# A graph layer and a four-layer attention mixer on one core: PSUM operands, one moved half edge step, and another order at the beginning of the FFN

## What was changed

Three things are changed. The shifts and sums of the first three query groups keep their per-head numbers in PSUM (`per_head`, bank 6) and do one VectorE instruction of 1,280 columns instead of five of 256; the shift of the keys reads the spread maximum from PSUM (bank 7) and does one instruction for a chunk instead of one for a tile, without the copy to SBUF. The edge table has ten halves instead of 11 in the projections of layers 1 to 3 and two instead of one at FFN tile 7 there, and the attention stage has its halves at tiles 0, 3 and 6 instead of 2, 5 and 8. ScalarE takes an edge weight two attention tiles later than VectorE's half stands, and makes and turns the first two FFN rows before the last two of these; VectorE does the half of FFN tile 0 ahead of the attended rows of tile 10.

```diff
--- before.py
+++ after.py
@@ -77,13 +77,15 @@
 
     for L in range(LAYERS):
         for i in range(NT):
-            take(("a", L, i), int(i in (1, 4, 6, 8, 11, 13, 15, 18, 20, 22, 24) and (L > 0 or i >= 8)))
+            take(("a", L, i), int(i in ((1, 4, 6, 9, 11, 14, 16, 18, 21, 23) if L else (8, 11, 13, 15, 18, 20, 22, 24))))
         for x in range(len(CHUNKS)):
             take(("k", L, x), int(x in (2, 6)))
         for i in range(AHEAD):
-            take(("c", L, i), int(i in (2, 5, 8)))
+            take(("c", L, i), int(i in (0, 3, 6)))
+
         for i in range(NT):
-            take(("f", L, i), 1)
+            take(("f", L, i), 2 if i == 7 and L else 1)
+
     take(("end",), 2 * NB - h)
     return table
 
@@ -213,7 +215,6 @@
         nr_i = sb("nr_i", [P, NT], I32)
         nr_t = sb("nr_t", [P, NT])
         kmx = sb("kmx", [P, HID])
-        kmx_b = xh[:, 0, :]
 
         iota_row, before_p = kmx[:, 0:P], kmx[:, P:2 * P]
         km = sb("km", [128, C])
@@ -295,6 +296,7 @@
         def psH(i, half):
             return bank[2 + (2 * i + half) % 3][:, 0:4 * P].rearrange("p (k n) -> p k n", k=4)
 
+        per_head = bank[6][0:P, 0:2 * G * HEADS]
         weights = bank[5][0:P, 0:2 * HEADS * W7].rearrange("p (k h w) -> p k h w", k=2, h=HEADS)
 
         def psC(c):
@@ -781,22 +783,30 @@
             def shifted_queries(L, g):
                 v.wait_ge(q_read, L * NT + g * G + G)
                 rows = group(qe, g).rearrange("p j (h d) -> p (j h) d", d=DH)
-                link(nc.vector.tensor_reduce(out=s40[:, :], in_=rows, axis=AX.X, op=ALU.max))
-                for j in range(G):
-                    heads = slice(j * HEADS, (j + 1) * HEADS)
-                    ins = nc.vector.tensor_tensor(rows[:, heads, :], rows[:, heads, :],
-                                                  s40[:, heads].unsqueeze(2).to_broadcast([P, HEADS, DH]), ALU.subtract)
+                if g < EARLY:
+                    link(nc.vector.tensor_reduce(out=per_head[:, 0:G * HEADS], in_=rows, axis=AX.X, op=ALU.max))
+                    ins = nc.vector.tensor_tensor(rows, rows, per_head[:, 0:G * HEADS].unsqueeze(2).to_broadcast([P, G * HEADS, DH]), ALU.subtract)
+                else:
+                    link(nc.vector.tensor_reduce(out=s40[:, :], in_=rows, axis=AX.X, op=ALU.max))
+                    for j in range(G):
+                        heads = slice(j * HEADS, (j + 1) * HEADS)
+                        ins = nc.vector.tensor_tensor(rows[:, heads, :], rows[:, heads, :],
+                                                      s40[:, heads].unsqueeze(2).to_broadcast([P, HEADS, DH]), ALU.subtract)
                 ins.then_inc(qsub, 1)
 
             def query_sums(L, g):
                 v.wait_ge(qexp, L * NG + g + 1)
                 rows = group(qe, g).rearrange("p j (h d) -> p (j h) d", d=DH)
                 link(nc.vector.tensor_reduce(out=qsum[:, :], in_=rows, axis=AX.X, op=ALU.add))
-                link(nc.vector.reciprocal(qsum[:, :], qsum[:, :]))
-                for j in range(G):
-                    heads = slice(j * HEADS, (j + 1) * HEADS)
-                    ins = nc.vector.tensor_tensor(rows[:, heads, :], rows[:, heads, :],
-                                                  qsum[:, heads].unsqueeze(2).to_broadcast([P, HEADS, DH]), ALU.mult)
+                if g < EARLY:
+                    link(nc.vector.reciprocal(per_head[:, G * HEADS:2 * G * HEADS], qsum[:, :]))
+                    ins = nc.vector.tensor_tensor(rows, rows, per_head[:, G * HEADS:2 * G * HEADS].unsqueeze(2).to_broadcast([P, G * HEADS, DH]), ALU.mult)
+                else:
+                    link(nc.vector.reciprocal(qsum[:, :], qsum[:, :]))
+                    for j in range(G):
+                        heads = slice(j * HEADS, (j + 1) * HEADS)
+                        ins = nc.vector.tensor_tensor(rows[:, heads, :], rows[:, heads, :],
+                                                      qsum[:, heads].unsqueeze(2).to_broadcast([P, HEADS, DH]), ALU.mult)
                 ins.then_inc(q_norm, 1)
 
             v.wait_ge(gp_stored, TABLES_STORED)
@@ -833,13 +843,12 @@
                 need(n)
                 v.sem_inc(km_dg, 1)
                 v.wait_ge(km_b, L + 1)
-                link(nc.vector.tensor_copy(kmx_b[:, :], psX[0:P, 256:512]))
                 i = 0
                 for x, n in enumerate(CHUNKS):
-                    for i in range(i, i + n):
-                        ins = nc.vector.tensor_tensor(keys_of[:, i, :, :], keys_of[:, i, :, :], kmx_b.rearrange("p (c f) -> p c f", c=C), ALU.subtract)
-                    ins.then_inc(kd, 1)
-                    i += 1
+                    rows = keys_of[:, i:i + n, :, :]
+                    nc.vector.tensor_tensor(rows, rows, psX[0:P, 256:512].rearrange("p (c f) -> p c f", c=C).unsqueeze(1).to_broadcast([P, n, C, 128]),
+                                            ALU.subtract).then_inc(kd, 1)
+                    i += n
 
                     edges(EDGES["k", L, x])
 
@@ -896,6 +905,8 @@
                     edges(EDGES["c", L, i])
                 attended_stats(AHEAD - 1)
                 for i in range(NT):
+                    if i == 0:
+                        edges(EDGES["f", L, i])
                     if i + AHEAD < NT:
                         attended(i + AHEAD)
 
@@ -909,7 +920,7 @@
                         if i:
                             fed(i - 1)
 
-                    edges(EDGES["f", L, i], between)
+                    edges(EDGES["f", L, i] if i else (), between)
                     if i:
                         fed_stats(i - 1)
                     for g in range(EARLY, NG):
@@ -1222,12 +1233,18 @@
                 for i in range(AHEAD):
                     turned(("q", L, i + 1))
                     attended(i)
+                    if i >= 2:
+                        edge_weights(EDGES["c", L, i - 2])
+                f_rows(0)
+                turned(("f", L, 0), gain2, shift2)
+                f_rows(1)
+                turned(("f", L, 1), gain2, shift2)
+                for i in (AHEAD - 2, AHEAD - 1):
                     edge_weights(EDGES["c", L, i])
-                for i in range(4):
+                for i in range(2, 4):
                     f_rows(i)
-                turned(("f", L, 0), gain2, shift2)
-                turned(("f", L, 1), gain2, shift2)
                 for half in range(2):
+
                     hidden(L * 2 * NT, 0, half, ACT.Gelu, b1_mix[:, L, :])
                 for i in range(NT):
                     if i + 2 < NT:
```

## What the kernel has to compute

```python
xn = layernorm(x)                                   # x: 3125 x 256, float32
g  = gnn(xn, src, dst)                              # 50000 edges, 8 heads: q[dst]*k[src], segment softmax, sum of v[src]
h  = xn
for i in range(4):                                  # the mixer
    a = layernorm(h) * ln1_g[i] + ln1_b[i]
    q = softmax((a @ Wq[i]) * s, over the 32 columns of a head)
    k = softmax((a @ Wk[i]) * s, over all 3125 rows)
    h = h + (q @ (k.T @ (a @ Wv[i]))) @ Wo[i] + bo[i]     # per head
    f = layernorm(h) * ln2_g[i] + ln2_b[i]
    h = h + gelu(f @ W1[i] + b1[i]) @ W2[i] + b2[i]       # 256 -> 1024 -> 256
x  = x + g + h
out = x + routed_ffn(layernorm(x))                  # top half of the rows gets a weighted FFN
```

## Where the time went without the edit

| | before |
|---|---|
| median of 3 runs | 1792.0 us |
| profiled execution, own time / span | 1788.99 / 1787.0 us |
| mean granted clock of TensorE | 0.951 |
| busy: PE / DVE / ACT / POOL | 88% / 72% / 58% / 61% |
| chain that ended last: PE / DVE / POOL | 55% / 22% / 7% |

### One profiled run, no edit

How to read it: one execution, slowest core, us unless ns; L and a number is a source line. 1 busy time by engine, 2 the same in 40 slices (tenths; PEclk the granted TensorE clock), 3 DMA queues, 4 the chain that set the end, 5 groups by cost and what they waited for, 6 DMA issues and landing times.

```text
span 1787.0 us, 27031 instructions
## 1 busy us (share of the span) xinstructions
PE 1578.2 (88%) x8971; PEld 1295.8 (73%) x8971; DVE 1289.1 (72%) x3342; ACT 1044.0 (58%) x2782; POOL 1083.2 (61%) x882
## 2 busy tenths in 40 slices
PE   5989669999987799998867999998658999689999
PEld 3435358999745699996546999964557999578998
DVE  6348976877799688776986887789746866578623
ACT  2647436766664376666734776676237777369633
POOL 3317876777888667687786777887845776330000
PEclk9999899999998899999988999999878999899999
DMA  7666665656765646567665566685794656310002
GB/s 163 190 195 166 174 158 137 157 150 176 206 183 162 159 126 165 145 187 204 160 165 148 148 156 165 177 222 156 177 203 122 164 147 174 98 45 1 1 1 73
DMA packets 206243, 263.85 MB, mean 148 GB/s; under 512 B 119412, under 2 KB 151918, under 8 KB 206106
## 3 DMA queue, kind: packets, MB, share of 16 engines
q0 software_dynamic: 148128, 164.73, 37.3%
q1 hardware_dynamic: 56370, 95.84, 19.5%
q10 hardware_dynamic: 1608, 1.56, 0.4%
HBM read 190.42 MB, written 70.70 MB: 146 GB/s over the span
## 4 chain that ended last, share of the span: by engine, by line
PE 55%; DVE 22%; POOL 7%; issue 5%; SPq 4%; ACT 4%; DMA 3%; DVEq 0%; ACTq 0%; POOLq 0%
PE bank L1361 20%; PE bank L1370 19%; PE bank L1396 5%; POOL QWB L514 3%; PE bank L1458 3%; POOL KV L521 3%; DVE S L758 3%; DVE QWB L713 3%; DVE L L720 2%; PE bank L1343 2%; DVE S L745 2%; SPq L462 2%; PE bank L1435 2%; DMA KV<-kv_tab,src_i 1%; DVE kmx L808 1%
## 5 line engine op out<-in xcount | busy, mean ns | idle before, releaser
L514 POOL DMA_INDIRECT QWB<-q_tab,dst_i x400 | 497.1, 1243 | 202.7 <-issue 111.5
L521 POOL DMA_INDIRECT KV<-kv_tab,src_i x400 | 512.0, 1280 | 164.0 <-issue 118.5
L1361 PE MATMUL bank<-hT,w_big 128*128 128x125 f32 x4000 | 475.9, 278 | 0.0
L1361 PEld LDWEIGHTS bank<-hT,w_big 128*128 128x128 f32 x4000 | 465.9, 195 | 0.3
L1370 PE MATMUL bank<-w_down,hg 128*125 128x256 f32 x2000 | 453.8, 380 | 0.0
L1370 PEld LDWEIGHTS bank<-w_down,hg 128*125 128x125 f32 x2000 | 367.0, 188 | 50.7
L1114 ACT ACTIVATE hg<-bank,b_mix 128x125 f32<-128x125 f32 x800 | 226.6, 372 | 74.2 <-PE bank L1361 73.7
L1417 PE MATMUL bank<-w_qkv,hT 128*125 128x512 f32 x400 | 195.3, 612 | 0.0
L1103 ACT ACTIVATE hT<-bank,ln 128x125 f32<-128x125 f32 x200 | 90.1, 451 | 144.7 <-PE bank L1343 139.8
L758 DVE SCALAR_TENSOR_TENSOR S<-S,same 125x264 f32<-125x264 f32 x320 | 158.3, 495 | 11.3
L713 DVE TENSOR_TENSOR QWB<-QWB,KV 125x256 f32<-125x256 f32 x400 | 141.1, 418 | 13.2 <-DMA KV<-kv_tab,src_i 12.3
(11 more groups left out here) (244 smaller groups left out, 2122.1 us busy)
## 6 DMA issues: line engine op xcount, KB each, us to landing
log<-S SPq DMA_DIRECT2D x80, 595.0 KB
QWB<-q_tab,dst_i POOLq DMA_INDIRECT x400, 4.2
KV<-kv_tab,src_i POOLq DMA_INDIRECT x400, 5.8
kv_tab<-kvs SPq DMA_DIRECT2D x5, 1137.5 KB
log<-S SPq DMA_DIRECT2D x80, 69.1 KB
w_big<-in_L_mix_W SPq DMA_DIRECT2D x4, 1024.0 KB, 8.3
w_down<-in_L_mix_W SPq DMA_DIRECT2D x4, 1024.0 KB, 16.7
xm<-in_x SPq DMA_DIRECT2D x5, 560.0 KB
```

The costliest lines, as they stand in the source:

```text
L514: gp.indirect_dma_start(out=Q[:, b % 2, t, :], out_offset=None, in_=q_tab, in_offset=bass.IndirectOffsetOnAxis(ap=dst_i[:, b * T + t:b * T ...
L521: gp.indirect_dma_start(out=KV[:, b % 2, t, :], out_offset=None, in_=kv_tab, in_offset=bass.IndirectOffsetOnAxis(ap=src_i[:, b * T + t:b * ...
L1361: ins = mm(psH(i, half)[:, k, :], w_big[:, c, (4 * half + k) * 128:(4 * half + k + 1) * 128], columns_in[:, c, :], start=(c == 0), stop=(c ...
```

## Forecast, written ahead of the run

VectorE was taken to bound the projections, ScalarE's list the attention stage and TensorE the FFN. Projections 27 + keys 3 + attention 16 - FFN 8 - gathers 7 - elsewhere 4 = 27 us, so 1765 us, range 1746 to 1784.

## Timing with the edit

The edit saved 2.4% of the run time.

| | before | after |
|---|---|---|
| median | 1792.2 us (4 runs, 1787.7 to 1795.1) | 1750.4 us (4 runs, 1745.8 to 1751.3) |
| ratio to before | | 0.9764, 95% interval 0.9737 to 0.9791 |
| span of the profiled execution | 1787.0 us | 1749.1 us |
| mean granted clock of TensorE | 0.951 | 0.959 |
| VectorE instructions, busy | 3342, 1289.1 us | 3170, 1274.5 us |

The kernel is 41.8 us faster. The mean granted clock rose a little, but TensorE was busy for 1,578.2 us before and 1,577.0 after, so what went is waiting and not matmul time. To see where, each layer is cut at five points of the timeline: its first projection matmul, the first transpose of the key maxima, the end of the bias addition to the product matrix, the first up projection of the FFN, and the end of its last down projection.

A forecast was written before the change was run, and what follows sets the result against it.

The forecast's parts named there:

- The attention stage: Beginning of the FFN: ScalarE still waits for logits, but earlier, with one row ahead; 4 us a layer, 16 in all.
- A wide instruction: Projections: six wide instructions of about 1.49 us for six times five of 0.42, 0.6 us less each, 3.6 a layer.
- The moved half: Projections of layers 1 to 3: one half fewer, about 4.2 us less in each.
- The gathers' own pace: GpSimd's gathers, without pause in the projections, were to take back a quarter of the projections' gain, 7 us.
- The first layer's projections: Layer 0 projections: 3.6 us less, from the wide instructions alone.
- The FFN was to pay 8 us: FFN tile 7: added half meets the last group's query sums; TensorE loses 2 to 3 us in three layers, 8 in all.
- The rival: Whole layer: gathers are the pace, savings become waits, the doubled half stalls the FFN 5 us a layer; 1800 us.
- The keys' shift: Key shifts fall from 8.6 to 7.5 us a layer and a 0.4 us copy goes; about half on the path, 3 us.
- 4 us were to end elsewhere: Deduction from the gain: 4 us may end elsewhere, at no named place in the kernel.

## Looking back

### Why the time fell by more than was predicted

The measured time fell from 1792.2 to 1750.4 us, by 41.8 us; 27 were predicted, to 1765 us with a range of 1746 to 1784. The direction and the range held, while single terms missed by up to 9 us.

The main cause is ScalarE's order of work in the attention stage of each layer. The work on the graph's edges runs beside the layers in halves: every second half forms logits on VectorE, whose exponentials ScalarE takes, and the others sum values, which needs nothing of ScalarE. ScalarE used to take the exponentials at the very tile where VectorE stood, and made four normalised rows before it turned the first one for the FFN; so it waited up to 7.8 us for the logits, and TensorE with it (7.70 us in the second layer). The change takes these weights two attention tiles later and makes and turns the first two FFN rows ahead of the last ones. This order alone, on the kernel before, took it to 1766.4 us (ratio 0.9849, 0.9830 to 0.9869), 27.6 of the 41.8 us (21.8 of 37.9 by the profiled executions); undone in the changed kernel, with the edge halves left at their new places, the attention stages went from 92.1 back to 117.3 us (116.8 before the change) and the kernel took 1766.1 us. The order has two parts, the later weights and the earlier rows, and no run has only one of them.

Point by point:

- **The attention stage was put at 4 us a layer, 16 in all. It gave 24.7 us, and this is the step that failed most.** The mechanism was right, a wait in ScalarE's list with TensorE behind it. The size was taken from a layer whose late half forms logits, as if all layers kept a wait for it. The layers differ: an odd number of halves ahead makes that half a sums half, for which ScalarE takes nothing. The third layer, where only the middle one of the three halves forms logits, fell from 29.4 to 19.2 us, and the first, second and fourth by 6.6, 5.3 and 2.6.
- **A wide instruction was put at 0.6 us less than five narrow ones, 3.6 us a layer. It saves about 0.28 us**, as five take 1.77 us from start to end and not five times 0.421. With the five instructions and the key tiles put back the kernel took 1760.3 us beside 1793.2 for the kernel before, so both together are worth 8.9 us, where 14.4 and 3 had been put. The Trainium skill, "VectorE: DVE Perf Modes", section "The TRN2 errata", gives (N + 151)/0.96 ns for a float32 addition of two tensors with N columns; for 1,280 columns that is an estimate of 1,491 ns and for 256 one of 424 ns. The subtractions and products here agree with it to 1.5%: 1,482 to 1,498 and 418 to 421 ns. Its section "The DRAIN you can't avoid" adds that a next instruction that is not held (not kept until all earlier ones have finished) starts earlier, and the 1.77 us show this.
- **The moved half was put at 4.2 us in each of three layers. It was 7.1 us**: with it put back the projections of these layers took 21.4 us more (the whole kernel 7.2, as other stages got shorter). Its work was priced to the moment where ScalarE could take over, 4.2 us, and the busy time of VectorE does differ by about 4.7 us in the second layer; the rest is idle time that went as well, of which waits for gathers are 4.1 us in the three layers.
- **The gathers' own pace was to take back 7 us of what the projections give, and this is seen.** VectorE's waits for gathers in the four projection stages went from 0.9 to 6.8 us, 3.66 of them in one wait of the fourth layer. In all, the projections gave 17.4 us, against 27 less 7. That this is so near is in part luck, as the wide instructions were put too high and the moved half too low.
- **The first layer's projections were to give 3.6 us and gave none** (86.2 and 86.5 us). VectorE's edge work starts there when the first gathers land, at 157.17 us before and 156.62 after. The 2.3 us by which the stage itself started earlier became a wait for them (2.16 us), and what the wide instructions saved behind it, 1.4 us, is all that came through.
- **The FFN was to pay 8 us for the second half at tile 7, and paid 8.0 us** (827.0 to 835.0), but the match is in part luck. TensorE idles 2.56 us in the second layer and 3.38 in the fourth; with the move put back these are gone, yet the FFN gets only 4.5 us back, all of it in the second and third layers (205.6 to 201.2 and 202.6 to 201.8 us). The fourth layer's FFN stays at 225.9 us (223.0 before the change), as a longer wait for a transfer, told below, takes the place of the 3.38 us.
- **The rival, that gathers set the pace of the whole layer, is wrong.** With the attention stages 25.8 us longer again (VectorE's and ScalarE's order there put back), the first three FFN stages changed by 1.1 us at most. They come near to it in the projections, where GpSimd issues them almost without pause, yet VectorE waits for them 6.8 us of 329.2 there, and in the second layer it is busy 53.8 of 56.6 us.
- **The keys' shift was to give 3 us and the stage gave 4.3; 4 us were to end elsewhere, and the rest of the span grew by 0.5.** With 8.7 us more from the attention stage and 2.6 less from the projections these are 10.9 of the 14.8 us that the prediction was short. The other 3.9 lie between the medians and the two profiled executions.

Put back one by one, the parts are worth 18.9 (the attention stage), 7.2 (the move) and 8.9 us (the wide instructions), 35.0 together; the difference to 41.8 lies within the noise of three such figures (about 11 us, an estimate from their intervals). But ScalarE's order is worth 27.6 us alone and 14.7 when it is undone, which is more than the noise (21.8 and 16.9 by the profiled executions). One place shows a part of why. In the fourth layer ScalarE waits for a store of the sums, which stands on SyncE's queue behind the reloads of x and of the skip rows. ScalarE's timeline, before and after:

```profile
1344.54 0.22 ACT L1130 ACTIVATE L<-M 125x8 f32<-125x8 f32 x1 [22.89 <-DMA log<-S]
```
```profile
1307.18 0.22 ACT L1141 ACTIVATE L<-M 125x8 f32<-125x8 f32 x1 [18.36 <-DMA log<-S]
```

SyncE's queue, before and after:

```profile
1295.85 32.53 SPq L462 DMA_DIRECT2D kvs<-skip_d  x2
1328.41 5.75 SPq L441 DMA_DIRECT2D log<-S  x4
```
```profile
1260.72 30.64 SPq L464 DMA_DIRECT2D kvs<-skip_d  x2
1291.41 6.33 SPq L443 DMA_DIRECT2D log<-S  x4
```

The reloads start when the context products are done, whatever the attention stage does, and the store follows them. TensorE idles for this before, 18.8 us, and after, 15.9 us:

```profile
1347.44 0.65 PE L1343 MATMUL bank<-ident,qe 125*128 125x125 f32 x2 [18.80 <-ACT hT L1104]
```
```profile
1309.16 0.65 PE L1360 MATMUL bank<-ident,qe 125*128 125x125 f32 x2 [15.92 <-ACT hT L1115]
```

An attention stage that is longer only shortens this wait: with ScalarE's order put back the fourth layer's stage took 4.8 us more and its FFN 7.7 us less. The transfers varied too: from the first reload to the store passed 55.8 us in the changed kernel, 53.9 with ScalarE's order put back, and 46.6 with VectorE's order put back as well, where TensorE's wait was down to 7.98 us. Why they took less is not shown, nor is the rest of what fails to add up; no run took the reloads away.

### What to carry to other kernels

When an engine that feeds the critical one works through a list in order, look for the item that waits for a third engine, and ask what behind it does not need that item: here, two places down for this item and an earlier place for the two rows behind it were worth 27.6 us of 1792 without a single instruction less. Price instructions that follow each other by the start and end of the run of them (1.77 us for five) and not by the mean of one (0.42), and check the price of a wait in every layer, as the same step can hold other work there. A stage that is sped up in front of a transfer with its own start may give little: find the wait that it will meet.

### What the runs showed of the hardware

A VectorE operation on two tensors in SBUF can hold up an indirect gather that GpSimd starts while it runs, and the same operation with its second operand in PSUM did so hardly ever. Of the 37 gathers that started while a wide instruction of 1,280 columns with both operands in SBUF ran, 34 took over 1.26 us, up to 2.53; with the second operand in PSUM it was 1 of 36 in the changed kernel, where the others took 1.21 us, and 5 of 105 in the three experiments that keep these instructions. The delay goes with how much of the VectorE instruction is left: the gather that took 2.07 us started 0.99 us before the instruction's end, the one of 1.43 us 0.35 us before it, and in 25 of the 37 the extra time over 1.21 us is what was left less 0.12 to 0.13 us. Of the 24 gathers that started ahead of the wide instruction only 2 took over 1.26 us. GpSimd's groups in the kernel before, in the changed one, and in the wide one with operands in SBUF:

```profile
L514 POOL DMA_INDIRECT QWB<-q_tab,dst_i x400 | 497.1, 1243 | 202.7 <-issue 111.5
L521 POOL DMA_INDIRECT KV<-kv_tab,src_i x400 | 512.0, 1280 | 164.0 <-issue 118.5
```
```profile
L516 POOL DMA_INDIRECT QWB<-q_tab,dst_i x400 | 491.7, 1229 | 205.8 <-issue 111.5
L523 POOL DMA_INDIRECT KV<-kv_tab,src_i x400 | 499.9, 1250 | 140.7 <-issue 120.6
```
```profile
L524 POOL DMA_INDIRECT KV<-kv_tab,src_i x400 | 515.7, 1289 | 137.7 <-issue 121.2 <-DVE S L748 16.5
L517 POOL DMA_INDIRECT QWB<-q_tab,dst_i x400 | 503.0, 1258 | 181.6 <-issue 114.6 <-DVE L L723 67.0
```

The mean of the key and value gathers was 1,250 to 1,256 ns in the four kernels with these operands in PSUM and 1,280 to 1,289 ns in the four with them in SBUF, whether five narrow instructions or one wide one read them. Both kinds of gather together, that is up to 27 us of GpSimd's busy time; how much of it reaches the total is open, as the two kernels' times (1757.4 and 1750.4 us) have intervals that overlap. The Trainium skill, "SBUF — State Buffer", section "Who interferes with whom", says that "a DVE instruction with two SBUF inputs contends with a GpSimd instruction that reads SBUF" (DVE is VectorE) and that one with at most one SBUF input, outside the two-port modes, does not. The trace agrees with that rule for these gathers, whose row numbers (`src_i`, `dst_i`) lie in SBUF: 34 of 37 against 1 of 36.
